# Two ring sizes of a two-layer graph network: twelve adjacency places and four split tiles, from ten and five

**Profile.** The page is one execution under the profiler, slowest core; times in us unless marked ns, Lnnn a source line. Parts: engine busy times, 40 slices in busy tenths (PEclk is TensorE's granted clock), DMA queues, the critical chain, the costliest instruction groups (busy, mean ns, idle before and its releaser), DMA issues.

```text
span 305.7 us, 3868 instructions; the slowest of 8 cores (301.8 to 305.7 us)
## 1 busy us (share of the span) xinstructions
PE 288.3 (94%) x1183; PEld 199.2 (65%) x1183; DVE 259.2 (85%) x375; ACT 189.6 (62%) x293; POOL 228.9 (75%) x149
## 2 busy tenths in 40 slices
PE   7689799979999999999999999999999999999991
PEld 7343355646877658766887668765887678866541
DVE  3478977999999995999999997999899989994734
ACT  4555614566576646867499736784597746943740
POOL 3466893999995667978889969979899969950302
PEclk9999799999999999999999999999999999999997
DMA  6999999998689879999799969999899989940001
GB/s 130 328 369 279 343 330 341 317 339 280 225 271 284 272 185 244 193 366 301 184 323 289 346 219 226 285 369 323 250 176 357 340 270 233 311 202 0 0 0 34
DMA packets 18165, 77.46 MB, mean 253 GB/s; under 512 B 2145, under 2 KB 2401, under 8 KB 14946
## 3 DMA queue, kind: packets, MB, share of 16 engines
q1 hardware_dynamic: 16560, 71.97, 74.9%
q10 hardware_dynamic: 1586, 5.26, 7.3%
HBM read 76.96 MB, written 0.26 MB: 253 GB/s over the span
## 4 chain that ended last, share of the span: by engine, by line
PE 60%; DMA 21%; DVE 6%; POOL 4%; ACT 3%; SPq 3%; issue 2%; POOLq 0%; DVEq 0%; ACTq 0%
DMA adj<-in_adj_t 21%; PE agg_ps L450 10%; PE agg_ps L437 9%; PE agg_ps L433 9%; PE agg_ps L434 9%; PE gate_agg_ps L541 8%; POOL tile_lo L1094 3%; DVE deg_ps L889 2%; PE scr L496 2%; PE scr L484 2%; PE logit_ps L433 2%; PE logit_ps L437 2%; PE logit_ps L434 2%; PE agg_ps L468 1%; SPq L390 1%
## 5 line engine op out<-in xcount | busy, mean ns | idle before, releaser
L1094 POOL TENSOR_TENSOR tile_lo<-adj,tile_hi 128x1024 fp32r<-128x1024 f32 x69 | 179.2, 2621 | 30.4 <-ACT tile_hi L678 30.4
L889 DVE TENSOR_TENSOR deg_ps<-deg_ps,adj 128x1024 f32<-128x1024 f32 x112 | 137.4, 1227 | 10.0 <-DMA adj<-in_adj_t 3.0
L678 ACT ACTIVATE tile_hi<-adj 128x1024 fp32r<-128x1024 f32 x89 | 92.8, 1055 | 39.9 <-DMA adj<-in_adj_t 20.5
L433 PE MATMUL agg_ps<-tile_hi,h_hi 128*128 128x512 f32 x178 | 74.9, 421 | 0.0
L450 PE MATMUL agg_ps<-adj,msg 128*128 128x512 f32 x148 | 68.6, 604 | 5.2 <-DMA adj<-in_adj_t 5.2
L437 PE MATMUL agg_ps<-tile_lo,h_hi 128*128 128x512 f32 x178 | 70.0, 393 | 1.6 <-DVE tile_lo L903 1.6
L434 PE MATMUL agg_ps<-tile_hi,h_lo 128*128 128x512 f32 x178 | 69.4, 390 | 0.0
L450 PEld LDWEIGHTS agg_ps<-adj,msg 128*128 128x128 f32 x148 | 27.8, 194 | 36.3 <-issue 28.4
L903 DVE TENSOR_TENSOR tile_lo<-adj,tile_hi 128x1024 fp32r<-128x1024 f32 x20 | 39.3, 1966 | 0.8 <-ACT tile_hi L678 0.8
L437 PEld LDWEIGHTS agg_ps<-tile_lo,h_hi 128*128 128x128 f32 x178 | 33.4, 188 | 10.1 <-DVE tile_lo L903 2.1
L434 PEld LDWEIGHTS agg_ps<-tile_hi,h_lo 128*128 128x128 f32 x178 | 33.5, 188 | 8.6 <-issue 2.4
(11 more groups left out here) (127 smaller groups left out, 340.4 us busy)
## 6 DMA issues: line engine op xcount, KB each, us to landing
adj<-in_adj_t SPq DMA_DIRECT2D x80, 512.0 KB, 12.3
adj<-in_adj_t SPq DMA_DIRECT2D x25, 1024.0 KB, 10.7
gate_adj<-in_adj_t ACTq DMA_DIRECT2D x10, 512.0 KB, 10.1
x<-in_x SPq DMA_DIRECT2D x3, 512.0 KB, 13.9
gate_adj<-in_adj_t SPq DMA_DIRECT2D x2, 512.0 KB, 8.1
x<-in_x SPq DMA_DIRECT2D x2, 256.0 KB, 3.9
w_sb<-in_weights SPq DMA_DIRECT2D x1, 384.0 KB, 15.3
out<-node_a SPq DMA_DIRECT2D x2, 128.0 KB, 1.7
```

The lines of the kernel that those rows point to most:

```text
L433: pe.matmul(dst, w_hi, m_hi, start=start, stop=False)
L678: act.activation(tile_hi[:, tile_slot(unit), :, :], adj_unit(b, k), ACT.Copy).then_inc(hi_ready, 1)
L889: dve.tensor_tensor(deg_ps[:, :, :], deg_ps[:, :, :], here, ALU.add).then_inc(deg_added, 1)
L1094: pool.tensor_tensor(tile_lo[:, s, :, :], adj_unit(b, k), tile_hi[:, s, :, :].bitcast(F32), ALU.subtract).then_inc(lo_pool_ready, 1)
```

**Starting point.**

| what | value |
|---|---|
| time, median of 3 runs | 309.63 us (309.01 to 310.36) |
| profiled execution's own time | 307.56 us |
| its span, slowest core | 305.7 us (cores 301.8 to 305.7) |
| TensorE busy | 288.3 us, 94% |
| VectorE busy | 259.2 us, 85% |
| GpSimd busy | 228.9 us, 75% |
| ScalarE busy | 189.6 us, 62% |
| adjacency and other reads | 76.96 MB, mean 253 GB/s |

**Task.**

```python
h = relu(layernorm(x))                                  # 4096 x 128
inv_deg = 1 / (adj.sum(axis=1) + beta)
x = x + inv_deg[:, None] * (adj @ h + beta[:, None] * h) @ kernel + bias
h = relu(layernorm(x))
messages = h @ W_msg + b_msg
logits = (messages @ W_q) @ (messages @ W_k).T / sqrt(128) + gate_bias
gates = sigmoid(logits) * adj * adj                     # adj is also the recency prior
updated = relu(concat([h, gates @ messages], axis=1) @ W_upd + b_upd)
x = x + layernorm(updated) * gamma + beta_ln
```

**Modification.**

`RING` is the number of 512 KB places for adjacency units, `TILE_RING` the number of tiles for the high and the low part of a split unit. A place has 4 KB on each partition, and a tile 4 KB for the high and 4 KB for the low part, so both kernels use 80 KB on each partition for the three rings together.

```diff
-RING = 10
-TILE_RING = 5
+RING = 12
+TILE_RING = 4
```

**Outcome.** The edit cost 5.6% of the run time.

The changed kernel takes 326.39 us (325.74 to 326.94) against 309.32 us for the kernel before (both the median of four runs), 1.056 times the time before (95% interval 1.052 to 1.060). Its profiled execution took 326.88 us, with a span of 324.8 us on the slowest core.

What follows compares the result with a forecast made beforehand. TensorE was taken to bound the kernel once the adjacency stream runs; 309.6 us plus 9 for late units in six gated blocks, minus 3 for the deeper adjacency ring, gave about 315.5 us, range 308.5 to 322 us.

Steps and rivals of the forecast that it cites:

- The start of each high part moves back by 1.36 us or more: ScalarE's high-part start moves from the end of the fifth unit before to the fourth: at least 1.36 us later.
- TensorE drains faster than GpSimd fills: Split units: TensorE needs 1.36 us each, GpSimd 2.62 us per low part; the tile ring carries GpSimd's lead.
- units 8 and 9 come about 1.5 us late: Gated blocks, units 4 to 9: five tiles just cover the burst; four cost about 1.5 us per block, 9 us over six.
- The deeper adjacency ring gives 2 to 3 us back: Two more adjacency places issue transfers earlier, cutting part of ScalarE's 20.5 us of transfer waits; credit 2 to 3 us.
- The other side: Late transfers thin ScalarE's lead, four tiles cover the burst, about 2 us of TensorE's waits vanish: 307.5 us; faster given 0.17.

**Why the forecast of 315.5 us had the right side and too small a size.**

The main cause of the measured 17 us lies on ScalarE. Each block of target nodes has 16 units of the adjacency matrix, numbered from 0; ScalarE writes the high part of a unit, GpSimd or VectorE the low part, and TensorE uses both. With four tiles for the high parts, ScalarE can start unit 8's high part only when TensorE has finished unit 4 and not unit 3. That is 2.7 us later, and ScalarE's in-order list carries the delay on to the variance of the layer norm, to the low part of unit 9 and to the ReLU, which had next to no slack. TensorE then stands still for 2.36 us in each of blocks 3 to 6, and its clock, which falls to half around the end of the stop, costs 1.35 us more each time. With five high and four low tiles the kernel took 311.47 us, with four high and five low 325.39 us, beside 307.76 us before the change.

- *The start of each high part moves back by 1.36 us or more, more where TensorE does other work between.* Right: unit 8's moved by 2.70 us, one unit and one logits pass.
- *TensorE drains faster than GpSimd fills, and the ring carries GpSimd's lead through units 4 to 9.* The place was right (TensorE stops at unit 9), the weight of the mechanism was not. A lead shortened on GpSimd's side alone, by four low tiles under five high ones, cost 3.7 us; four high tiles under five low ones cost 17.6 us. The forecast followed GpSimd's list of low parts and left out what else stands in ScalarE's list behind a held tile: the variance, which GpSimd's next instructions wait for, and the ReLU. When unit 9's low part was given to VectorE, the ReLU stopped TensorE for 2.17 us at almost the same place, and the time fell only to 322.24 us.
- *With four tiles, units 8 and 9 come about 1.5 us late, and over six gated blocks that is 9 us on the path.* This is the step that failed by most, and it failed by what it left out. As standing still alone the term was near: only unit 9 was late, by 2.36 us in four blocks and 1.43 us in one, and block 2 had no such wait, 4 x 2.36 + 1.43 = 10.9 us. That 1.5 us in six blocks comes near to it is in part luck. But the forecast put the price of a stop beyond the stop itself at nothing, and TensorE's clock has one. Around the end of each of these four stops on the slowest core the granted clock fell to half for some 3 us. With ten matmuls put into each stop the clock stayed at 1.00, the blocks fell from 37.4 to 36.05 us, and the kernel took 321.69 us; in the changed kernel itself, the four stops of 32 (four on each of eight cores) after which the clock did not fall stand in blocks of 35.9 to 36.0 us. That is 4 x 1.35 = 5.4 us. With the right terms the sum is 309.6 + 10.9 + 5.4 = 325.9 us, beside 326.39 us measured. It comes that near because two small things cancel: on one core, a block grew from 33.2 to 37.4 us, 0.5 us more than 2.36 + 1.35 (short delays around the stop and behind it), while the slowest core before already lost 1.7 us in blocks 3 to 7 (167.8 against 166.1 us on most others).
- *The deeper adjacency ring gives 2 to 3 us back.* It gave nothing that can be told from zero beside four tiles: 1.056 times the time before with twelve places, 1.054 with ten. ScalarE's waits for transfers did shrink, in the mean of the cores from 11.7 to 8.2 us, but they shrank to 5.0 us with ten places and four tiles too. The forecast itself had noted that TensorE hardly waited for transfers; the credit should have been zero. With five tiles, twelve places do not fit, and what they would give there is open.
- *The other side: late transfers are what thins ScalarE's lead, and four tiles still cover the burst.* It did not happen with four tiles. With eight places and five tiles it does: transfers hold ScalarE for 33.3 us, and the time is 330.10 us.

**What to carry to other kernels.**

A ring that an in-order engine writes also holds up everything that stands behind that write in the engine's list. Before taking a buffer away, find the instruction that will wait for the later release, add up the work between the old and the new release, and follow the delay through the whole list to each thing that the bounding engine needs; where there is no slack it goes through almost in full, as here 2.7 us on ScalarE became a stop of 2.36 us. Then ask what the bounding engine pays beyond the stop: here its clock added 1.35 us, more than half as much again. Where a buffer has two halves with different writers, size them apart: here the fifth low tile is worth 4 us beside five high ones and nothing beside four, while five high and four low tiles beat four high and five low ones by 14 us. And a wait of the other engines that the bounding engine does not share is no credit.

**What the runs showed of the hardware that was not expected.**

- A stop of TensorE of 2.36 us, in a stretch that is otherwise back to back, was followed by a low clock most times and not always: 28 of 32 times in the changed kernel, at a price of 1.2 to 1.5 us (blocks of 37.2 to 37.4 us against 35.9 to 36.0 us). The fall began between 0.4 us before TensorE was at work again and 1.5 us after. In block 7 the stop was 1.4 us; the clock did not fall there on any core, and the block grew by 1.9 us in all.
- Waits of the same length can lie on top of each other. Removing TensorE's 2.4 us wait for the low part of unit 9 uncovered one of 2.17 us for the ReLU about 1 us further on, and the block shortened only from 37.4 to 37.2 us.
- With eight adjacency places the cores fell apart in pairs of neighbours (0 and 1, 2 and 3, 4 and 5, 6 and 7). In four runs, 15 of 16 pairs had one core that took 11 to 19 us longer than its neighbour, and which of the two it was changed from run to run. With ten places the two differed by 3.9 us at most. Why a shallow ring hurts one core of a pair and not the other, no run shows.
